# First transfers cut by need, one convolution tile patched instead of two, and a small setup moved ahead of the products

**Profiler page.** How to read it: one execution, slowest core, us unless ns; L and a number is a source line. 1 busy time by engine, 2 the same in 40 slices (tenths; PEclk the granted TensorE clock), 3 DMA queues, 4 the chain that set the end, 5 groups by cost and what they waited for, 6 DMA issues and landing times.

```text
span 338.8 us, 7024 instructions
## 1 busy us (share of the span) xinstructions
PE 330.4 (98%) x2626; PEld 320.4 (95%) x2626; DVE 218.6 (65%) x438; ACT 179.2 (53%) x284; POOL 207.6 (61%) x220
## 2 busy tenths in 40 slices
PE   6999999999999999999999999999999999999996
PEld 6778889899999999999999999999999999999996
DVE  3999999474534576977597773778397743522353
ACT  3239978352465358723776439563865326522222
POOL 4988689164894458927495667998694435333310
PEclk9999999999999999999999999999999999999999
DMA  6999999845742104120267752121120203022200
GB/s 172 368 419 366 203 180 196 172 124 165 234 124 64 47 12 123 37 83 8 74 164 190 217 140 56 63 63 36 45 69 29 94 18 95 31 80 56 39 33 31
DMA packets 27025, 39.95 MB, mean 118 GB/s; under 512 B 4272, under 2 KB 22640, under 8 KB 26992
## 3 DMA queue, kind: packets, MB, share of 16 engines
q1 hardware_dynamic: 25808, 32.93, 32.0%
q0 software_dynamic: 1152, 6.55, 10.0%
q10 hardware_dynamic: 32, 0.02, 0.0%
HBM read 38.12 MB, written 1.37 MB: 117 GB/s over the span
## 4 chain that ended last, share of the span: by engine, by line
PE 75%; DVE 12%; issue 7%; POOL 2%; DMA 2%; SPq 1%; ACT 0%; DVEq 0%; POOLq 0%; ACTq 0%
PE U L974 44%; PE DN L1007 25%; DVE oc L1135 5%; DVE prod L1128 3%; PE M L841 3%; PE M L927 2%; DMA cr<-in_ctx_rev 2%; POOL av L563 1%; POOL hT_lo L572 1%; DVE tz L1101 1%; DVE sc L1183 1%; PE DN L882 1%; PE DN L883 1%; PE DN L880 1%; DVE bst L1159 0%
## 5 line engine op out<-in xcount | busy, mean ns | idle before, releaser
L974 PE MATMUL U<-xT_hi,w_hi 128*128 128x256 f32 x488 | 127.2, 283 | 0.0
L974 PE MATMUL U<-xT_hi,w_lo 128*128 128x256 f32 x488 | 125.1, 280 | 0.0
L572 POOL TENSOR_TENSOR hT_lo<-av,hT_hi 128x512 fp32r<-128x512 f32 x55 | 75.8, 1379 | 55.7 <-ACT hT_hi L786 55.6
L974 PE MATMUL U<-xT_lo,w_hi 128*128 128x256 f32 x488 | 96.7, 280 | 0.0
L974 PEld LDWEIGHTS U<-xT_hi,w_hi 128*128 128x128 f32 x488 | 92.0, 189 | 0.6
L974 PEld LDWEIGHTS U<-xT_hi,w_lo 128*128 128x128 f32 x488 | 92.0, 189 | 0.2
L974 PEld LDWEIGHTS U<-xT_lo,w_hi 128*128 128x128 f32 x488 | 74.3, 188 | 0.0
L786 ACT ACTIVATE hT_hi<-av 128x512 fp32r<-128x512 f32 x60 | 37.9, 632 | 60.5 <-PE DN L1007 60.3
L1244 DVE TENSOR_TENSOR sil<-G,U 128x512 f32<-128x512 f32 x44 | 30.1, 684 | 57.1 <-PE U L974 51.9
L1007 PE MATMUL DN<-w_hi,hT_hi 128*128 128x256 f32 (+1 forms) x248 | 63.9, 290 | 0.1
L1007 PE MATMUL DN<-w_lo,hT_hi 128*128 128x256 f32 (+1 forms) x248 | 61.5, 281 | 0.0
(11 more groups left out here) (147 smaller groups left out, 477.7 us busy)
## 6 DMA issues: line engine op xcount, KB each, us to landing
G<-gate_rows SPq DMA_DIRECT2D x136, 64.0 KB, 2.1
w_raw<-in_w SPq DMA_DIRECT2D x8, 800.0 KB, 14.8
w_lo<-in_w POOLq DMA_DIRECT2D x8, 800.0 KB, 9.2
w_raw<-in_w SPq DMA_DIRECT2D x10, 512.0 KB, 4.3
G<-gate_rows SPq DMA_DIRECT2D x16, 128.0 KB, 2.9
tz<-taps_with_d SPq DMA_DIRECT2D x1, 1024.0 KB, 10.1
ct<-in_ctx_t SPq DMA_DIRECT2D x4, 256.0 KB, 5.1
out_x<-xs SPq DMA_DIRECT2D x8, 128.0 KB, 1.8
```

What stands on the lines that cost most here:

```text
L572: pool.tensor_tensor(hT_lo[:, q % 2], av[:, q % AVR], hT_hi[:, q % 2].bitcast(F32), ALU.subtract).then_inc(hT_lo_ok, 1)
L974: mm = pe.matmul(dst, w[:, col + t * step:col + t * step + P], xp[:, n % 2, t, :], start=(i == 0), stop=(i == len(parts) - 1))
```

**Starting point.**

| | before |
|---|---|
| time, median of 3 runs | 340.56 us (340.4 to 341.2) |
| the profiled execution: its own time | 340.87 us |
| the profiled execution: span of the trace | 338.8 us |
| PE busy | 330.4 us (98%) |
| DVE busy | 218.6 us (65%) |
| ACT busy | 179.2 us (53%) |
| POOL busy | 207.6 us (61%) |
| first convolution unit on PE starts | 9.48 us |
| third convolution unit on PE starts | 12.77 us |
| first product on DVE starts | 12.64 us |
| first up product on PE starts | 44.95 us |

**Computes.**

```python
x = x + jnp.tanh(g_xattn[0]) * _L0_xattn_ref(ctx_2048, ctx_2048, _layernorm(x, axis=-1), ssm_kernel, D, 8)

def _L0_xattn_ref(k, v, q, ssm_kernel, D, head_dim):     # each (8, 128, 256), 16 heads of 8 rows
    kv = jnp.einsum('bhil,bhjl->bijhl', k_, v_)
    kv_f = jnp.fft.rfft(kv, n=fft_size)
    kernel_f = jnp.fft.rfft(ssm_kernel, n=fft_size)
    y = jnp.fft.irfft(kv_f * kernel_f, n=fft_size)[..., :L]
    out = y + kv * D[None, None, None, :, None]
    out = jnp.einsum('bijhl,bhil->bjhl', out, q_)
...
x = x + jnp.tanh(g_ffn[0]) * _L0_ffn_ref(_layernorm(x, axis=-1), ...)      # 64 experts, top 6
x = x + jnp.tanh(g_xattn[1]) * _L1_xattn_ref(..., _layernorm(x, axis=-1), ctx_2048)
x = x + jnp.tanh(g_ffn[1]) * _L1_ffn_ref(_layernorm(x, axis=-1), ...)      # 8 experts, top 2
```

**Patch.** SP now issues the left halves of the first two heads' tiles, then the context rows of the first two pairs of heads (both t) in one transfer, then the right halves of the same tiles under a semaphore of their own, and the small parameters. Everything else waits for `taps_out`, the written copy of the taps: tiles 2 and 3 (now with D in them), the rest of the context rows, the third piece of x. Only pair 0 is patched. DVE runs `setup()` before its first unit instead of after its fourth, and PE turns the first four batches of queries before unit 1 instead of before unit 0.

```diff
-PATCHED = 2
-Q_TURN = (0, 10)
+PATCHED = 1
+Q_TURN = (1, 10)
...
+CTX_FIRST = 2
...
-            windows(0, 2, toep_in[0])
-            sp.dma_start(cr0[:, 0], ctx_rev[:, 0, 0]).then_inc(ctx_in[0], 16)
-            sp.dma_start(cr0[:, 1], ctx_rev[:, 0, 1]).then_inc(ctx_in[1], 16)
+            windows(0, 2, toep_in[0], 0, P)
+            sp.dma_start(cr0[:, :, 0:CTX_FIRST], ctx_rev[:, 0, :, 0:CTX_FIRST]).then_inc(ctx_in[0], 16)
+            windows(0, 2, right_in, P, P)
+            sp.dma_start(small[:, 0:S_D], small_d[:, 0:S_D]).then_inc(small_in, 16)
+            sp.wait_ge(taps_out, 16)
             windows(2, 2, toep_in[1])
-            sp.dma_start(small[:, 0:S_D], small_d[:, 0:S_D]).then_inc(small_in, 16)
+            sp.dma_start(cr0[:, :, CTX_FIRST:HPAIRS], ctx_rev[:, 0, :, CTX_FIRST:HPAIRS]).then_inc(ctx_in[1], 16)
             x_piece(2)
-            sp.wait_ge(taps_out, 16)
             windows(4, 4, toep_in[2])
...
-                    if v < ZR:
-                        pool.wait_ge(ctx_in[t], 16)
-                    else:
+                    if v < CTX_FIRST:
+                        pool.wait_ge(ctx_in[0], 16)
+                    elif v < HPAIRS:
+                        pool.wait_ge(ctx_in[1], 16)
+                    if v >= ZR:
                         pool.wait_ge(conv_ps, NT * (v - ZR + 1))
...
                 if v < PATCHED:
                     pe.wait_ge(patched, 2 * (v + 1))
+                    if t == 1:
+                        pe.wait_ge(right_in, 16)
                 elif v < HPAIRS:
-                    pe.wait_ge(toep_in[2 if hp < 4 else 3], 16)
+                    pe.wait_ge(toep_in[1 if hp < 2 else 2 if hp < 4 else 3], 16)
...
             patch(0)
+            dve.wait_ge(ctx_in[0], 16)
             for t in range(NT):
-                dve.wait_ge(ctx_in[t], 16)
                 outer(dve, 0, t, z_dve)
-            patch(1)
...
+            setup()
...
             for k in range(HALF):
                 unit(k)
                 if k == 3:
-                    setup()
                     stats_q(2)
```

More of the change, by code:

```diff
@@ L346, in build @@
         toep_in = [sem(f"toep_in{i}") for i in range(4)]
-        patched = sem("patched")
+        patched, right_in = sem("patched"), sem("right_in")
         w0_in = [sem(f"w0_in{i}") for i in range(L0)]
@@ L400, in _, with windows @@
         def _(sp):
-            def windows(first, n, signal):
+            def windows(first, n, signal, at=0, columns=2 * P):
                 if first < 2 * PATCHED:
-                    src = bass.AP(conv_pad.tensor, first * PADROW, [[1, P], [PADROW, n], [1, 2 * P]])
+                    src = bass.AP(conv_pad.tensor, first * PADROW + at, [[1, P], [PADROW, n], [1, columns]])
                 else:
-                    src = bass.AP(taps_d.tensor, first * (3 * P), [[1, P], [3 * P, n], [1, 2 * P]])
-                sp.dma_start(tz[:, first:first + n], src).then_inc(signal, 16)
+                    src = bass.AP(taps_d.tensor, first * (3 * P) + at, [[1, P], [3 * P, n], [1, columns]])
+                sp.dma_start(tz[:, first:first + n, at:at + columns], src).then_inc(signal, 16)
             def x_piece(i):
```

**Outcome.** Change in run time: -0.56%.

| | before | after |
|---|---|---|
| time, median | 340.49 us (6 runs) | 338.46 us (6 runs) |
| ratio, 95% interval | | 0.9944 [0.9933, 0.9956] |
| span of the profiled execution | 338.8 us | 336.7 us |
| PE busy | 330.4 us | 328.7 us |
| third convolution unit starts on PE | 12.77 us | 11.90 us |

The kernel became faster by 2.03 us (340.49 - 338.46), or 0.6%. Lines of the changed kernel stand 2 to 8 numbers further down: the patch L1101 is L1108, the product L1128 is L1136, the first matmul of a unit L880 is L887.

A forecast was written before the change was run, and what follows sets the result against it. The prediction took PE (98% busy) to bound the kernel, so the gain is what PE idles less: 0.8 + 0.5 + 0.3 = 1.6 us, giving 339.0 us, with a range of 338.0 to 340.3 us.

The forecast's parts named there:

- PE's third unit would start near 12.0 us: Convolution's opening on PE: the third unit, at 12.77 us before, starts near 12.0 us, 0.8 us gained.
- VectorE would gain near 2 us: VectorE ahead of the products: no second patch, and the setup (0.91 us for its first instruction) moves before them.
- one wait of PE for a bank, 0.5 us, would go: PE's gap at 21.17 us in the convolution, about 0.5 us with its issue time, goes.
- part of a wait near 43 us would go: PE's 0.8 us wait for a product near 43 us shrinks, counted as 0.3 us in the sum.
- Afterwards PE is the limit: After the opening and shorter bank waits, PE limits the kernel and the shift should be kept to the end.
- ScalarE's weight splitting or the low half of xT: At the first up product: either may set its start and cost some of the shift; no size given.
- x or the context rows could come too late: Before unit 4: if x or the rows land after 16 us, GpSimd and DVE stall; kernel ends near 341.8 us.
- The sum, 0.8 + 0.5 + 0.3 = 1.6 us: Whole kernel: 0.8 us from the opening, 0.5 from the gap at 21.17 us, 0.3 from the wait near 43 us.

**Why the prediction was right, and where a step of it missed.**

The prediction said 339.0 us with a range of 338.0 to 340.3; 338.46 us was measured. It forecast 1.6 us and got 2.03.

The main cause of the gain: VectorE starts its fifth product 1.78 us earlier (18.56 us instead of 20.34), because the second patch no longer stands ahead of the products and the setup stands in the hole that it left, in time in which VectorE would wait. About half of it (0.97 us) is an earlier fourth product, which after the change starts as soon as PE's fourth unit is through; the other half (0.96 us) is the setup, gone from between the fourth and the fifth product; 0.15 us is lost to a small instruction of VectorE that took longer. With only these two edits, and the first tiles and context rows sent as before, the fifth product started at 18.73 us and the kernel took 0.9933 [0.9911, 0.9956] of the time before; the whole change took 0.9944 [0.9933, 0.9956]. Neither edit does it alone: without the patch the ratio was 0.9972 [0.9955, 0.9989], because VectorE then waited 1.22 us for PE; with only the setup ahead it was 1.002 [1.0004, 1.0036], because VectorE had no hole to put it in.

- That PE's third unit would start near 12.0 us, 0.8 us earlier, with the patch gone, the first patch at 7.0 us and the query transposes between the first two units: right, 11.90 us. The pieces were right too: first patch 7.00, unit 0 at 8.36 (8.5 said), unit 1 at 10.17 (10.2 said).
- That VectorE would gain near 2 us and the setup would cost nothing ahead of the products: right in the main, 1.78 us at the fifth product, and the setup ended 0.29 us before the first product could start.
- That one wait of PE for a bank, 0.5 us, would go: mis-sized. There were two, at the ninth and tenth units, of 0.53 and 0.33 us beyond PE's own steps, and with a rest of 0.07 us they gave 0.9 us. The second has no row in the list of PE's waits; it is a gap between two starts in the timeline, 22.03 to 22.36 us in the kernel before. This term was 0.4 us too small.
- That part of a wait near 43 us would go and add 0.3 us: wrong. It is 0.75 us in both traces. The step behind it, "Afterwards PE is the limit", failed: from its fifth product on VectorE waits for nobody, PE waits for it in the convolution unit k = 22 (43.20 us before), and in all eight kernels that unit started 22.86 or 22.87 us after the fifth product. A wait whose both ends move together does not shrink: PE arrived 1.78 us earlier by then, and the product came 1.78 us earlier. Since PE waits for VectorE there, its lead behind this unit is VectorE's, whatever it had gained before.
- That ScalarE's weight splitting or the low half of xT might eat some of it: it did not. The first up product came 1.78 us earlier (44.95 and 43.17), as the convolution unit ahead of it did.
- That x or the context rows could come too late behind the wait for the written taps, for 341.8 us: it did not happen. The weights had waited for the taps before the change, too. The taps landed 2.9 us after their issue instead of 4.3, x at 13.0 us, and VectorE asked for it at 15.89. GpSimd did stand idle 0.57 us for the context rows, and PE's weight load 0.25 us for tiles 2 and 3 at 14.50 us, which cost PE 0.1 us.
- The sum, 0.8 + 0.5 + 0.3 = 1.6 us, came near the 1.78 us at the first up product partly by luck: 0.4 us too little for the vanished waits and 0.3 us too much for the late one nearly cancel. The rest of the 2.03 us lies far behind the convolution and in no term.
- That rest, the last 0.3 us of the lead, came at 93.5 us, where the kernel before has a wait of 0.30 us of PE's weight load for GpSimd (a low half, made behind gate rows that land late) that the changed kernel has not. The same 0.3 us came in five of the six experiments, the one with the setup moved alone among them, and went the other way in the one with one patch and the setup ahead. What shifts it was not tried; it isn't shown to belong to this change.

The divided transfers were the part that looked like the core of the change. Alone, with the transposes moved, they gave 0.9974 [0.996, 0.9988]. But on top of the other two parts they are worth 0.17 us at the fifth product (18.73 to 18.56), which neither the times nor two single traces resolve. In the traces the fourth product came 0.43 us earlier with them (15.12 and 14.69), and the small instruction between the two products took 0.25 us longer (0.37 and 0.62). They and the missing patch look like two ways to the same hole: either the patch is gone, or it stands where VectorE waits. This is read from the traces; the kernel with the transfers divided, both patches and the setup ahead was not run, and the transfers were not tried without the move of the transposes.

**What to carry to other kernels.**

Where two engines feed each other and one of them waits for nobody over a long stretch, measure a change by when that engine starts the stretch, and not by when its partner starts; then ask what that start itself hangs on, which here was in part the partner. A small piece of work gains by being moved only if the place it moves to is idle: look for the hole first, and make it in the same edit. And read gaps from the starts in the timeline as well as from the list of waits, which had one of two here.

**What the runs showed of the hardware.**

Some small instructions of VectorE lasted until an instruction of GpSimd ended, whatever their size. In the changed kernel two of the setup's three instructions, on 128x2 elements, ran from 8.73 to 9.73 and from 9.72 to 10.74 us, and GpSimd's outer products, two in a row from 8.22 us, ended at 9.71 and 10.71. The one between them started at 9.65 us, 0.03 us before GpSimd's second, and took 0.16 us. The second outer product in GpSimd's timeline of this kernel:

```profile
9.68 1.03 POOL L393 TENSOR_TENSOR z<-cr 128x512 f32<-128x512 f32 x1
```

In the kernel with the setup put back the three took 0.61, 0.15 and 1.01 us. The page "SBUF — State Buffer" of the Trainium skill, section "Who interferes with whom", says that a VectorE instruction in a two-port mode, which `tensor_scalar` can enter, contends with GpSimd for a shared pair of ports, and that whoever issues first gets the pair for the whole instruction. It says too that a VectorE instruction with two inputs in SBUF contends with a GpSimd instruction that reads SBUF. The traces agree for the setup (one input) by the ends above. They agree for the patch (two inputs): its two instructions took 0.61 us together at 7.00 us in the changed kernel, with no outer product of GpSimd under way, and 2.17 us at 10.55 us in the kernel before, beside them. A 128x2 instruction of GpSimd that was under way from 7.14 to 7.90 us did not lengthen them. Of VectorE's products, which read one input from PSUM, those beside GpSimd's outer products took 0.67 to 0.69 us as well.

So the price of such an instruction is set by its place: the same setup stood 1.0 us ahead of the next instruction in the kernel before, 1.5 us with the setup put back into the changed kernel, and 1.9 us with the setup moved alone into the kernel before; in the changed kernel it took 2.0 us, in a hole, where it costs nothing. With the setup put back the fifth product came 0.2 us later than expected, and with the setup moved alone 0.35 us later. The longer setups are part of that; the first `TENSOR_SCALAR` of the statistics, 0.17 us in both against 0.62 us in the changed kernel and 0.47 us in the kernel before, worked the other way.
